# A one-layer vision tower on eight cores: later second-batch transfers, split token centring, moved token turn and gate order

### Which function is being tuned?

```python
# x: [16, 1, 128, 512]; 1024 patches of 8x8 per image, C = 64, 8 heads of 8
h = einsum('bnk,ek->bne', patches, W) + b + pos_embed          # tokens
# attention without softmax, on layernorm(h); k and v are the heads, normalised per head
k, v = _ln(qkv, kw, kb, 8), _ln(qkv, vw, vb, 8)
kv = einsum('bhnd,bhne->bhde', k, v) / N
h = h + (einsum('bhnd,bhde->bhne', qkv, kv) + layernorm(h))
# mixture of 16 experts, top 2, on x = layernorm(h); F = 128
w, idx = top_k(x @ gate_w + gate_b, 2); w = softmax(w)
moe = sum_k w[k] * (relu(x @ w1[idx[k]] + b1[idx[k]]) @ w2[idx[k]] + b2[idx[k]])
return h + layernorm(x + moe) * gamma + beta
```

### Which lines change?

Four things are changed. The issue of the second patches (and of what stands behind them on SyncE's queue) and the issues of `per_row` and `fixed` on ScalarE's queue wait until the first patches have landed. GpSimd centres the tokens of entry 0 in two halves; the second also waits for `den`. TensorE turns these tokens behind the gram product and not ahead of it, with one call of `keep_busy` (one dummy matmul) less; ScalarE copies the turned tokens out two steps later. Of the first gated tiles on VectorE, tile 0 goes ahead of tile 8, and tile 2 ahead of tile 10.

```diff
--- before.py
+++ after.py
@@ -43,7 +43,7 @@
 
 TURN = 8
 POOL_SLOTS = (1, 3, 5)
-DVE_FIRST = (8, 10, 0, 2, 12, 4, 14, 15, 6, 7)
+DVE_FIRST = (0, 8, 2, 10, 12, 4, 14, 15, 6, 7)
 DVE_ORDER = DVE_FIRST + tuple(g for g in range(16, B * STEP) if g % TURN not in POOL_SLOTS)
 RELU_ORDER = tuple(g for g in range(B * STEP) if g < EARLY or g % TURN in POOL_SLOTS)
 
@@ -199,7 +199,7 @@
         topi_ready, topf_ready, gats_ready, gates_ready, g_turned, g_copied = (
             sem(x) for x in ("topi_ready", "topf_ready", "gats_ready", "gates_ready", "g_turned",
                              "g_copied"))
-        n_ready_pool = sem("n_ready_pool")
+        n_ready_pool, hcen_first_ready = sem("n_ready_pool"), sem("hcen_first_ready")
         g0_copied, spread_ready = sem("g0_copied"), sem("spread_ready")
         s_done, relu_done, gated_dve, gated_pool, combined = (
             sem(x) for x in ("s_done", "relu_done", "gated_dve", "gated_pool", "combined"))
@@ -293,6 +293,7 @@
         def _(sp):
             sp.dma_start(embed_w[:, EMBED:], tok_w[:, :]).then_inc(wt_in, 16)
             sp.dma_start(pos_in_sb[:, :], pos[:, :]).then_inc(pos_in, 16)
+            sp.wait_ge(loaded[0], 16)
             sp.dma_start(xin[1][:, :], patches[1, :, :]).then_inc(loaded[1], 16)
             sp.dma_start(kvaug[C:C + 1, :], kv_bias.unsqueeze(0)).then_inc(k_bias_in, 16)
             sp.wait_ge(pos_in, 16)
@@ -326,6 +327,16 @@
                                         blocks(pos_in_sb)[:, half * TT:(half + 1) * TT],
                                         tokb.unsqueeze(1).to_broadcast([P, TT, C]), ALU.add).then_inc(posb_ready, 1)
 
+            def center_first_tokens(half):
+
+                its = slice(half * GROUPS // 2, (half + 1) * GROUPS // 2)
+                pool.wait_ge(hc_ready, half + 1)
+                pool.wait_ge(hmc_ready, 1)
+                if half == 1:
+                    pool.wait_ge(den_ready, 1)
+                nc.gpsimd.tensor_tensor(heads(hcen[0])[:, its], heads(hc[0])[:, its], per_head(hmc[0])[:, its],
+                                        ALU.add).then_inc(hcen_first_ready, 1)
+
             def center_tokens(k):
 
                 pool.wait_ge(hc_ready, 2 * k + 2)
@@ -400,7 +411,8 @@
 
             add_bias_to_positions(0)
             add_bias_to_positions(1)
-            center_tokens(0)
+            center_first_tokens(0)
+            center_first_tokens(1)
             center_tokens(1)
             bias_products(0)
             bias_products(1)
@@ -428,6 +440,7 @@
         def _(act):
             act.dma_start(xin[0][:, :], patches[0, :, :]).then_inc(loaded[0], 16)
             act.dma_start(eye, eye_in[:, :]).then_inc(eye_loaded, 16)
+            act.wait_ge(loaded[0], 16)
             act.dma_start(per_row_sb[:, :], per_row[:, :]).then_inc(per_row_in, 16)
             act.dma_start(fixed_sb[:, :], fixed[:, :]).then_inc(fixed_in, 16)
             act.wait_ge(eps_ready, 1)
@@ -542,10 +555,10 @@
             root_of_heads(0)
             root_of_tokens(0)
             kv_diagonals()
-            copy_ht(0)
             copy_m(0)
             square_heads(1, 0)
             copy_t(0)
+            copy_ht(0)
             square_heads(1, 1)
             copy_ht(1)
             root_again(0, 0)
@@ -976,8 +989,10 @@
 
             def turn_tokens(k):
                 pe.wait_ge(eye_loaded, 16)
-                pe.wait_ge(hcen_ready, k + 1)
+                if k == 0:
+                    pe.wait_ge(hcen_first_ready, 2)
                 if k == 1:
+                    pe.wait_ge(hcen_ready, 1)
                     pe.wait_ge(h_ready, 4)
                     pe.wait_ge(hm8_ready, 4)
                 for j in range(TT):
@@ -1162,10 +1177,9 @@
             keep_busy(spare, 2)
             pe.wait_ge(ss1_ready, 1)
             keep_busy(spare, 1)
-            turn_tokens(0)
             keep_busy(spare, 1)
             gram(0)
-            keep_busy(spare, 1)
+            turn_tokens(0)
             times_v(0)
             times_k(0)
             keep_busy(spare, 1)
```

### What did one profiled run look like?

One profiled execution on the slowest core, in us unless ns is written; L12 is line 12 of the kernel. 1 busy time (PEld: TensorE's weight loads), 2 busy tenths in 40 slices (PEclk: granted clock), 3 DMA queues, 4 the chain that ended last, 5 costly groups with the idle time before them and its releaser, 6 DMA issues.

```text
span 103.1 us, 1626 instructions; the slowest of 8 cores (101.6 to 103.1 us)
## 1 busy us (share of the span) xinstructions
PE 93.5 (91%) x502; PEld 47.5 (46%) x502; DVE 67.4 (65%) x243; ACT 37.1 (36%) x89; POOL 49.1 (48%) x53
## 2 busy tenths in 40 slices
PE   6757689999999999999999999999999999999920
PEld 6646578879536325433245334332532333324810
DVE  0219897997982899959529895584209617517691
ACT  0502633323687524023970204222403581520240
POOL 2014406501810999999400780946904389654000
PEclk9999999999999999999999999999999999999999
DMA  2982980000000000000000000000000000200002
GB/s 28 174 220 40 323 304 16 6 0 0 0 0 0 0 6 0 0 3 0 3 0 0 0 3 0 6 0 0 0 0 0 0 0 0 102 0 0 6 3 102
DMA packets 2059, 3.47 MB, mean 34 GB/s; under 512 B 385, under 2 KB 1282, under 8 KB 1922
## 3 DMA queue, kind: packets, MB, share of 16 engines
q1 hardware_dynamic: 1474, 2.86, 10.3%
q10 hardware_dynamic: 576, 0.50, 1.5%
HBM read 2.84 MB, written 0.52 MB: 33 GB/s over the span
## 4 chain that ended last, share of the span: by engine, by line
PE 74%; DVE 14%; DMA 6%; issue 2%; SPq 0%; ACT 0%; DVEq 0%
PE hid L1085 30%; PE py L1100 15%; PE m L1100 13%; DMA pos_in_sb<-in_pos 6%; PE m L1061 2%; PE m L1049 2%; DVE xn L737 2%; DVE h L708 2%; DVE res L940 2%; DVE halves L715 1%; PE m L963 1%; PE py L997 1%; PE m L997 1%; PE m L1134 1%; PE m L1025 1%
## 5 line engine op out<-in xcount | busy, mean ns | idle before, releaser
L807 DVE SCALAR_TENSOR_TENSOR hg<-hid,nb,gt 128x512 f32<-128x512 f32 x35 | 25.4, 746 | 20.5 <-PE hid L1085 11.5
L1085 PE MATMUL hid<-xs,w1f 64*128 64x512 f32 x128 | 32.9, 618 | 0.1
L398 POOL TENSOR_TENSOR hg<-rl,gt 128x512 f32<-128x512 f32 x21 | 26.4, 1274 | 13.7 <-ACT rl L506 10.7
L506 ACT ACTIVATE rl<-hid,per_row_sb 128x512 f32<-128x512 f32 x21 | 14.4, 687 | 29.9 <-PE hid L1085 26.0
L1085 PEld LDWEIGHTS hid<-xs,w1f 64*128 64x128 f32 x128 | 11.5, 185 | 17.7 <-issue 12.5
L1100 PE MATMUL py<-hg,w2f 128*64 128x512 f32 (+1 forms) x72 | 16.5, 578 | 0.0
L1100 PE MATMUL m<-hg,w2f 128*64 128x512 f32 (+1 forms) x72 | 14.6, 530 | 0.0
L963 PE MATMUL m<-ones 128*128 128x128 f32 x74 | 12.6, 316 | 1.5 <-POOL ones L316 1.0
L963 PEld LDWEIGHTS m<-ones 128*128 128x128 f32 x74 | 11.0, 217 | 2.3 <-POOL ones L316 1.0
L1100 PEld LDWEIGHTS py<-hg,w2f 128*64 128x64 f32 x72 | 4.6, 136 | 9.2 <-issue 7.6
L1100 PEld LDWEIGHTS m<-hg,w2f 128*64 128x64 f32 x72 | 4.4, 136 | 9.3 <-issue 9.1
(11 more groups left out here) (149 smaller groups left out, 109.0 us busy)
## 6 DMA issues: line engine op xcount, KB each, us to landing
w1f<-in_w SPq DMA_DIRECT2D x1, 1024.0 KB, 8.4
w2f<-in_w SPq DMA_DIRECT2D x1, 512.0 KB, 5.5
xin<-in_patches ACTq DMA_DIRECT2D x1, 256.0 KB, 3.8
pos_in_sb<-in_pos SPq DMA_DIRECT2D x1, 256.0 KB, 6.0
xin<-in_patches SPq DMA_DIRECT2D x1, 256.0 KB, 6.7
out<-res SPq DMA_DIRECT2D x1, 256.0 KB, 2.0
out<-res SPq DMA_DIRECT2D x2, 128.0 KB, 1.7
fixed_sb<-in_fixed ACTq DMA_DIRECT2D x1, 140.0 KB, 6.6
```

What stands on the lines that cost most here:

```text
L398: nc.gpsimd.tensor_tensor(hg[g % HRING][:, :], relued(g)[:, :], gt[k][n][:, :], ALU.mult).then_inc(gated_pool, 1)
L506: nc.scalar.activation(relued(g)[:, :], hid[g % GROUP][:, :], ACT.Relu, bias=b1s[:, c:c + 1]).then_inc(relu_done, 1)
L807: nc.vector.scalar_tensor_tensor(hg[g % HRING][:, :], hid[g % GROUP][:, :], nb1[:, c:c + 1], gt[k][n][:, :], ALU.max, ALU.mult).then_inc(g ...
L1085: nc.tensor.matmul(hid[(g + n) % GROUP][:, :], w1f[rows, pair_of(c)], xs[k][rows, :], start=True, stop=True).then_inc(s_done, 1)
```

### How long did it take before?

| what | value |
|---|---|
| median of 3 runs | 104.69 us (104.42 to 104.74) |
| the profiled execution, its own time | 105.01 us |
| its span on the slowest core (core 3) | 103.1 us |
| spans of the 8 cores | 101.6 to 103.1 us |
| granted TensorE clock, medians of the two dies | 0.996 and 0.993 |
| TensorE busy | 93.5 us (91%), 502 matmuls |
| VectorE, GpSimd, ScalarE busy | 67.4, 49.1 and 37.1 us |
| chain that ended last | PE 74%, DVE 14%, DMA 6% |
| start transfers, KB and us from issue to landing | first patches 256, 3.8; positions 256, 6.0; second patches 256, 6.7; fixed_sb 140, 6.6; per_row_sb 25, 6.9; eye 64, 6.2; w2f 512, 5.5; w1f 1024, 8.4 |

### Did it help?

The edit hardly moved the run time (-0.38%).

| what | before | after |
|---|---|---|
| median over 20 runs each | 104.50 us | 104.16 us |
| ratio after to before, 95% interval | | 0.9962 (0.9947 to 0.9977) |
| profiled execution, its own time | 105.01 us | 104.31 us |
| its span on the slowest core | 103.1 us (core 3) | 102.5 us (core 5) |
| its spans on the 8 cores | 101.6 to 103.1 us | 100.7 to 102.5 us |

What follows compares the result with a forecast made beforehand. The prediction took the positions' landing at 7.23 us, then VectorE's front part and an almost always busy TensorE, as the bound. Terms -1.4 + 0.3 - 0.15 + 0.05 + 0.05 = -1.15 gave 103.5 us, range 102.7 to 104.6.

Steps and rivals of the forecast that it cites:

- The transfer term: Kernel start: three transfers (421 KB) out of the positions' way let the positions land 1.4 us earlier, passing through nearly whole.
- The give-back for per_row_sb: ScalarE's first instruction needs per_row_sb, now issued about 3 us later, while VectorE wants the squares earlier: plus 0.3 us.
- The centring: Splitting it frees den (0.52 us beside GpSimd, 0.23 alone): minus 0.3, counted as minus 0.15 us after loss at the reciprocal.
- the turn: Behind the gram product, the token turn fills a wait of ScalarE's copy: plus 0.05 us.
- The gate order: First gated tiles on VectorE: later tile 10 costs plus 0.4 us, about 0.35 regained with VectorE one tile ahead.

### Why the direction was right and the size wrong

The forecast was 103.5 us, 1.19 below the 104.69 that was known then. The change brings 104.16 us, a ratio of 0.9962 (0.9947 to 0.9977) to 104.50, or 0.4 us: inside the stated range of 102.7 to 104.6, but a third of the forecast gain. The main cause of the measured gain is twofold: withholding three start transfers until the first patches have landed (the kernel with that alone: 103.92 us, ratio 0.9942, interval 0.9909 to 0.9975; 0.32 us on the mean core, 0.54 on the slowest), and the split centring with the moved turn (alone: 104.18 us, ratio 0.9958, 0.9937 to 0.9979; 0.26 us on the mean core).

**The transfer term failed.** The forecast said that the positions would land 1.4 us earlier, from their landing at 7.23 us on the one core of the profile and from the bytes withheld (421 KB) over the 220 GB/s of that stretch, that this would pass through to the end nearly whole, and that 0.3 us would be given back for per_row_sb. In four traces with the old issue order VectorE begins on the positions at 4.74 to 7.52 us, 5.99 in the mean of 32 cores and about 7.2 on the latest core of each; with the transfers withheld at 5.53, 5.75 and 5.48 us in the mean of eight cores and 6.0 to 6.4 on the latest. So the withheld transfers held an average core up by 0.4 us (5.99 - 5.59) and the latest by about 1.0. The means of single executions overlap (5.64 to 6.33 against 5.48 to 5.75), so the 0.4 is rough. The profile had shown a latest core, and 7.23 us was taken for the kernel's landing time. The second error was to turn bytes into time. Some 340 thousand bytes of later transfers had passed ahead of the positions on that core, 1.6 us at 220 GB/s as an estimate from the two; but the last part of the positions did not wait for the rate. With only the transfers withheld, 664 of the 688 thousand bytes of the loads issued up to the positions had moved by 4.5 us in the mean of the cores, and VectorE still began on them at 5.53; on one core the last 36 thousand took 1.0 us. What holds them is open. Issuing the second patches later still, behind the positions, did not bring the positions in earlier (5.50 us in the mean).

**A gain on the latest core is cut short by the next bound.** Where nothing else is late, what stands behind the tokens `h` follows them one to one: on the slowest cores of the two profiles span minus the start of `h` is 94.97 us before (103.1 - 8.13) and 94.81 after (102.5 - 7.69), with the gain of the centring in it. But the slowest core after the change was held by something else: its embedding weights landed at 5.18 us, the eight first embedding matmuls took 2.69 us where the slowest core before needed 1.43, and `h` began at 7.69 us although VectorE had the positions at 6.25 and their sums at 7.19. The first four of those matmuls, for which `h` waits, took 1.53 us; at the rate of the slowest core before they would take about 0.7 (an estimate, half of 1.43) and end before those sums. So between the slowest cores only 0.44 us of 1.4 came through.

**The give-back for per_row_sb was about 0, not 0.3.** From `h` to the first sums of squares the slowest cores took 2.23 us before and 2.22 after. On other cores the squares do wait for it, but no more than before: 5 of 32 cores were late by 0.04 to 0.81 us with the old issue order, 3 of 24 by 0.07 to 0.74 with the transfers withheld.

**The centring was undersized.** The forecast took 0.15 us of gain for the split centring and 0.05 against it for the turn. GpSimd now centres in two halves, the first before `den` (VectorE's denominators) begins and the second behind it. `den` fell from 0.52 to 0.23 us, the reciprocal beside the second half stayed at 0.55, and from `h` to the reciprocal the median core gained 0.29 us (4.65 to 4.36); up to the gram product 0.03 was given back, and the moved turn cost nothing behind it (gram product to attention matrix 2.62 us before and 2.61 after). Before the change `den` ended 0.07 to 0.09 us after GpSimd's 1.07 us centring, on all 32 cores traced with the undivided centring. The Trainium skill, "SBUF — State Buffer", section "SBUF: two separate sides", says that a VectorE operation with two SBUF inputs and a GpSimd operation that reads SBUF take a shared port pair by an exclusive lock. The trace agrees: `den` has two such inputs, while the reduction with one input beside the same centring took 0.22 us throughout. In these traces `den` always starts at the same point of the centring, so they do not tell a lock from another way of sharing.

**The gate order was right in its steps.** The forecast had 0.4 us lost where a hidden tile waits for the later tile 10 and 0.35 regained because VectorE is one tile ahead afterwards. The traces have 0.40 lost up to the first combine (11.15 to 11.55 us), 0.30 regained before the second entry's attention (4.09 to 3.79), and 0.1 lost at the end; VectorE gates tile 12 0.85 us sooner, counted from the first hidden tile. Alone it measures 1.0003 (0.9982 to 1.0025), so it is not the gain, and alone it costs at most 0.26 us, too little for what is missing from the forecast.

**What stays open.** Parts measured alone (transfers, centring with turn, gate order) sum, on the mean core, to -0.32 - 0.26 + 0.11 = -0.47 us; the change has -0.30. The changed kernel with the old gate order has -0.57 and 0.9926 (0.9896 to 0.9955), measured on another occasion beside its own runs of the kernel before. The order explains 0.1 of the 0.27 us between the two. In the 18 timed executions of the full change 14 of 144 cores had a mean granted clock under 0.985; they were 0.7 us longer than the others (102.27 against 101.58), and in 8 executions the slowest core was one of them. Before the change it was 7 of 200, with the gate order alone 6 of 96, with the transfers alone 2 of 56, with centring and turn alone 2 of 104, and in the change with the old gate order 0 of 48. Where traces caught such a core (core 7 before, mean clock 0.973), the clock had fallen to 0.50 between 8 and 12 us, after TensorE had waited 1.97 us for the second patches. The gate order acts at 31 us, and on none of the 64 cores traced does the granted clock fall between 17 and 99 us. Whether the change makes these cores more frequent or the count is chance was not settled, and no trace of the full change holds one. The count also misses cores: on core 7 with centring and turn alone the eight matmuls of the second patches took 2.71 us where most cores take 1.46, and the gram product started 2.24 us after `rden`, with a granted clock that reads 1.00.

A rare late core is a second thing to note. Of the 36 executions that wait for the first patches four took 105.5 to 107.0 us with one or two cores at 103.4 to 105.2 us; of the 84 with the old issue order none took over 105.39, apart from one execution of each group at about 118 us with a whole die slow. The one of the four that was traced (transfers alone, 105.61 us) has its gram product 2.11 and 2.67 us after `rden` on its two slow cores, behind the second patches. Whether the other three have the same cause was not seen, so whether the change makes them more frequent stays open too.

**The second patches as a hidden bound.** Issued behind the positions they make the kernel 2.6 us slower than before (107.26 us, ratio 1.025): on the slowest core TensorE idles 3.17 us for them, runs at half its clock for about 6 us, and the gram product, behind them in TensorE's order, starts 4.68 us after the reciprocal of the denominators instead of 1.19. The Trainium skill, "TensorE: Matmul & The Clock Gate", section "HAM oscillation — how this bites in real kernels", describes this pattern, a wait for a transfer after which the next matmuls run at the lower clock; the granted 0.50 behind the idle time agrees. The forecast weighed what waits for the positions and for per_row_sb, but not what waits for the second patches that were put back.

### What carries over to other kernels?

On several cores the time is the slowest core's, and the page shows that one: read when a start transfer lands on all cores, and in more than one execution, before its landing is put into a sum. A gain there counts only down to the next bound, so list the other things that must land (here weights, second patches and per_row_sb) with their times. A transfer that is put back has its own reader: if that stands ahead of critical work in an engine's order, it may be delayed only as far as its slack reaches.

### What did the runs show of the hardware?

- The landing of the same 256 KB start transfer differs by 1.9 to 2.7 us between the eight cores of one execution with the old issue order (5.35 to 7.25, 4.87 to 7.52), by 1.3 to 1.6 with the transfers withheld, and on one core between executions (core 3: 7.25 and 4.74).
- The landing of a start transfer is not bytes over rate: with only the transfers withheld, 664 of 688 thousand bytes had moved by 4.5 us in the mean of eight cores, while the positions began at 5.53; on one core the last 36 thousand bytes took 1.0 us at 35 GB/s.
- On the slowest core after the change eight embedding matmuls took 2.69 us instead of 1.43, behind 1.36 us of idle time, in a stretch whose granted clock reads 1.00. On core 7 with the transfers alone the eight matmuls of the second patches at 8.85 us took 2.72 us instead of 1.46, again at a granted clock of 1.00. The granted clock did not show this slowness at the start of the kernel; the durations did.
